# Reading order of VectorE's 32x32 transpositions, of a weight and of an activation tile

**Profiler page.** How to read it: one execution, slowest core, us unless ns; L and a number is a source line. 1 busy time by engine, 2 the same in 40 slices (tenths; PEclk the granted TensorE clock), 3 DMA queues, 4 the chain that set the end, 5 groups by cost and what they waited for, 6 DMA issues and landing times.

```text
span 1382.1 us, 23111 instructions
## 1 busy us (share of the span) xinstructions
PE 1223.1 (88%) x6284; PEld 1065.7 (77%) x6285; DVE 1071.5 (78%) x675; ACT 287.7 (21%) x288; POOL 400.9 (29%) x168
## 2 busy tenths in 40 slices
PE   0599899998889995989899989999997996999886
PEld 0488898888889995868788868888886875878775
DVE  7797479884677554999988999895959959959970
ACT  1332222222222221111112111122111121121111
POOL 5044434444434442212222122222221220221220
PEclk9999999999999998999999999999998998999998
DMA  6256766778876664967666676575856656665421
GB/s 155 64 181 204 230 198 209 231 216 247 248 215 218 233 218 138 234 163 177 169 169 162 163 178 169 148 195 129 194 134 158 167 138 154 164 152 148 119 69 41
DMA packets 154808, 238.35 MB, mean 172 GB/s; under 512 B 14098, under 2 KB 112530, under 8 KB 154770
## 3 DMA queue, kind: packets, MB, share of 16 engines
q1 hardware_dynamic: 90866, 134.60, 37.3%
q10 hardware_dynamic: 63904, 103.31, 25.8%
HBM read 170.46 MB, written 70.03 MB: 174 GB/s over the span
## 4 chain that ended last, share of the span: by engine, by line
issue 71%; POOL 19%; DVE 4%; PE 3%; DVEq 1%; DMA 1%; POOLq 0%; ACT 0%; ACTq 0%; SPq 0%
POOL x_in L370 12%; POOL u_split L384 6%; PE prod_ps L1078 3%; DVE wt L825 2%; DVE wt L821 1%; DMA x_dram<-x_in 0%; PE prod_ps L1014 0%; DVEq L915 0%; DVE turned L816 0%; POOL big L360 0%; DMA x_in<-in_x_dram 0%; DVEq L896 0%; DVE raw L814 0%; POOL big L359 0%; POOL big L363 0%
## 5 line engine op out<-in xcount | busy, mean ns | idle before, releaser
L1078 PE MATMUL prod_ps<-wt,u_split 128*128 x3312 | 772.0, 396 | 58.9 <-DVE wt L825 42.0
L1078 PEld LDWEIGHTS prod_ps<-wt,u_split 128*128 128x128 f32 x3312 | 633.4, 192 | 197.2 <-issue 64.3
L1014 PE MATMUL prod_ps<-t_split,u_split 128*128 128x400 f32 (+7 forms) x2304 | 383.2, 324 | 15.8 <-DVE u_split L788 15.4
L1014 PEld LDWEIGHTS prod_ps<-t_split,u_split 128*128 128x128 f32 x2304 | 369.0, 193 | 30.2 <-DVE u_split L788 20.3
L384 POOL TENSOR_TENSOR u_split<-plain,u_split 128x1024 fp32r<-128x1024 f32 x69 | 169.3, 2453 | 646.3 <-ACT u_split L495 646.3
L370 POOL TENSOR_TENSOR x_in<-x_in,y 128x1024 f32<-128x1024 f32 x63 | 210.2, 3337 | 290.0 <-DVE y L796 290.0
L816 DVE STREAM_TRANSPOSE turned<-raw 128x2048 f32<-128x2048 f32 x64 | 262.8, 4107 | 2.2
L825 DVE TENSOR_TENSOR wt<-turned,wt 128x2048 f32 (+1 forms) x64 | 232.4, 3631 | 9.0 <-DVE wt L821 9.0
L889 DVE STREAM_TRANSPOSE plain<-xn 128x1024 f32<-128x1024 f32 x69 | 146.0, 2117 | 92.8 <-POOL u_split L384 86.6
L502 ACT COPY res<-prod_ps 128x1024 f32<-128x1024 f32 x69 | 70.1, 1016 | 489.1 <-issue 309.0
L796 DVE SCALAR_TENSOR_TENSOR y<-step_row,len_f,prod_ps 128x912 f32<-128x912 f32 x64 | 74.3, 1161 | 125.8 <-PE prod_ps L1014 125.7
(11 more groups left out here) (158 smaller groups left out, 123.4 us busy)
## 6 DMA issues: line engine op xcount, KB each, us to landing
raw<-in_L_cond_weight_dram SPq DMA_DIRECT2D x256, 256.0 KB, 4.8
xn<-x_dram ACTq DMA_DIRECT2D x138, 256.0 KB, 2.8
out_dram<-res ACTq DMA_DIRECT2D x138, 256.0 KB
x_in<-in_x_dram SPq DMA_DIRECT2D x64, 512.0 KB, 4.1
strip<-kpad_dram SPq DMA_DIRECT2D x64, 512.0 KB, 4.7
x_dram<-x_in ACTq DMA_DIRECT2D x64, 512.0 KB, 3.9
kpad_dram<-kmat SPq DMA_DIRECT2D x4, 64.0 KB, 3.6
c_sb<-in_L_cond_C_dram SPq DMA_DIRECT2D x1, 32.0 KB, 2.2
```

What stands on the lines that cost most here:

```text
L1014: ins = T.matmul(acc[:, lo:hi], u[:, lhs, m, :], t[:, rhs, lo - P * m:hi - P * m], start=(m == 0 and (lhs, rhs) == (0, 0)), stop=last, ski ...
L1078: ins = T.matmul(prod_ps[:, s, HALF * half:HALF * half + HALF], u_split[s][:, lhs, c, :], wt[:, bass.ds(at_buf + at_w, HALF)], start=(c == ...
```

**Starting point.**

| | before |
|---|---|
| median of 3 executions | 1382.3 us (1381.92 to 1383.4) |
| span of the profiled execution | 1382.1 us |
| TensorE matmuls, busy | 1223.1 us, 88% |
| VectorE busy | 1071.5 us, 78% |
| weight transposition, L816 | 64 x 4107 ns = 262.8 us |
| tile transposition, L889 | 69 x 2117 ns = 146.0 us |
| weight low part, L825 | 64 x 3631 ns = 232.4 us |
| matmuls of stage two, L1078 | 3312, first at 552.2 us, last at 1369.1 us |
| idle time of TensorE just before L1078 | 58.9 us |

**Reference program.**

```python
# L0: K is made from log_dt, C, log_A_real, A_imag; n = 2 * L, L = 1024
y = irfft(rfft(u, n=n) * rfft(K, n=n)[None], n=n)[..., :L]
y = y + u * D[:, None]
x = x + y * (arange(L)[None, :] < length[:, None])[:, None, :]
# L1: weight is (16, 1024, 1024)
w = weight[adapter_ids]
x = x + einsum('bsi,boi->bso', x, w)
```

**Change tried.** The inner order of the reads is changed in both transpositions. A block of 256 neighbouring elements was read as 32 rows of 8, so that one 32x32 block takes every eighth element; it is now read as 8 groups of 32 neighbouring elements. The order of the writes stays. The input features then lie on the partitions in another order, the same one for weight and tile, so the products sum the same terms.

```diff
@@ matrix_piece, turn
                 V.transpose(turned[:, :, :].rearrange("p c (o r) -> p o c r", r=32),
-                            rp.rearrange("p o (r c) -> p o c r", c=CH)).then_inc(raw_used, 1)
+                            rp.rearrange("p o (c r) -> p o c r", c=CH)).then_inc(raw_used, 1)
@@ tile_turn
             V.transpose(plain[:, :].rearrange("p (c o r) -> p o c r", c=CH, r=32),
-                        xn[s][:, :].rearrange("p (o r c) -> p o c r", c=CH, r=32)).then_inc(tile_turned, 1)
+                        xn[s][:, :].rearrange("p (o c r) -> p o c r", c=CH, r=32)).then_inc(tile_turned, 1)
```

**After the run.** The kernel now needs 4.4% less time.

The changed kernel takes 1320.57 us (median of 4 executions, 1314.4 to 1323.59) against 1382.11 us (4 executions): a ratio of 0.9559, 95% interval 0.9527 to 0.9591, or 61.5 us less. The profiled executions span 1382.1 and 1318.4 us. All five engines run the same instructions in the same order as before.

What follows compares the result with a forecast made beforehand. VectorE was taken to bound stage two's tile steps with a weight piece, with TensorE the limit afterwards. Stage two's 57 us and stage one's about 3 us gave 1382 - 60 = 1322 us, between 1308 and 1350.

Steps and rivals of the forecast that it cites:

- VectorE sets the pace of steps with a piece: Stage two: weight transpositions start 12.46 us apart against TensorE's 10.8 us per tile; TensorE waits 42.0 us for the low part.
- The transpositions of a weight piece and of a tile become 2.3 and 1.2 us: VectorE's two transpositions: reading in order shortens 4.10 us to 2.3 and 2.10 us to 1.2.
- The 32 bytes between elements are the reason: Reads of both transpositions: the 32-byte stride causes 2.0 ns per element, against 1.1 ns for a subtraction reading in order.
- Only part of the VectorE time counts, since TensorE takes over at 10.8 us: Stage two: steps fall below TensorE's 10.8 us per tile, TensorE becomes the limit, and saved VectorE time counts only partly.
- The new step is 12.46 - 1.8 - 0.9 = 9.8 us: Stage two tile step with a weight piece: the two transpositions save 1.8 and 0.9 us, from 12.46 to 9.8 us.
- Stage two keeps a floor of 69 x 10.8 = 745 us, and 15 us above it: Stage two, 817 us: 72 us above the 745 us floor; 15 us stay for two-tile matrices and entry, 57 us go.
- Stage one gains 3 us: Stage one: seven pieces stretch a head a little, so faster transpositions save about 3 us.
- The rival, that nothing gets shorter and the reads meet GpSimd worse: Both transpositions: rate independent of stride, in-order reads meet GpSimd or writes worse, about 1390 us; chance of slower 0.07.

**Why the prediction was right.**

The time is 61.5 us shorter because VectorE no longer paces stage two. Before, a tile step that carried a weight piece took 12.46 us of VectorE's time against 10.8 to 10.9 us of TensorE's, and TensorE idled 45.3 us between the matmuls of that stage; after, it idled 6.3 us, and the same 3312 matmuls were busy for 756.2 us instead of 772.0 us, in part because TensorE's granted clock was 0.50 for a while behind a wait (10 matmuls in 3.9 us behind one of 8.06 us, against 19 in 4.1 us at clock 1.00). These two make 54.8 us of the 63.7 us between the two profiled executions.

*VectorE sets the pace of steps with a piece.* Right. With the transpositions as before and GpSimd's subtraction cut to 32 of 1024 columns, so that VectorE's subtraction of the weight's low part took 2.29 us instead of 4.4 us, the kernel took 1333.9 us instead of 1381.1 us: shortening another part of the step brings time back too.

*The transpositions of a weight piece and of a tile become 2.3 and 1.2 us.* Right, 2.31 and 1.23 us instead of 4.11 and 2.12 us. The estimate came from a subtraction of as many elements that took 2.29 us undisturbed.

*The 32 bytes between elements are the reason.* Right in kind, and the runs say where it begins: with every second element read (8 bytes) the weight transposition also took 2.31 us, with every fourth (16 bytes) 3.84 us, with every eighth 4.10 us. The Trainium skill, page "SBUF — State Buffer", section "Door 1: The DMA port swizzle", speaks of 16-byte lines with a penalty for each access that crosses to a new one; these durations agree with at least two elements per line being enough. The same passage can be read as making four fp32 elements of distance free, and at 16 bytes the measured 3.84 us decides against that. Also, the Trainium skill, page "Vector Engine (DVE) Microarchitecture Reference", section "3.8 The reshape front-end and per-opcode configuration", calls the transposition "Pipelined to sustain one element per cycle per lane"; the measured 2311 ns for 2048 elements, 1.13 ns per element, against 1.12 ns for the undisturbed subtraction, fits an engine that transposes at its plain pace; how many cycles that is, no run here shows. The prediction took the distance for the whole reason. Of the 4.10 us at 32 bytes, 0.26 us go with a busy TensorE: while TensorE stood still the same transposition took 3.84 us.

*Only part of the VectorE time counts, since TensorE takes over at 10.8 us.* Right, and this made the size right: 175.8 us of transposition time went and 61.5 us came out. With the weight transposition alone read in order the kernel was 48.1 us faster and with the tile transposition alone 34.1 us, 82 us if they are added. TensorE's matmuls made up 56% of the chain of work that ended last, where they had been 3%.

*The new step is 12.46 - 1.8 - 0.9 = 9.8 us.* Mis-sized, without harm, since TensorE's 10.8 us is the longer one either way. It kept the subtraction of the weight at the 4.45 us that it takes beside GpSimd. In fact it fell from a mean of 3631 to 2581 ns, since VectorE reaches it at another moment. A step of the after trace holds 0.48 + 2.31 + 1.25 + 1.23 + 2.29 = 7.6 us of VectorE's work. A part came back elsewhere: the cast beside GpSimd took 2.39 us at 994.75 us, and its mean rose from 1.20 to 1.31 us; the addition of the identity took up to 2.50 us, and its mean rose from 0.55 to 0.73 us. The subtraction lost 67.2 us in all, and these two gained 6.8 and 11.7 us.

*Stage two keeps a floor of 69 x 10.8 = 745 us, and 15 us above it.* The size is right, 762.1 us and so 17 us above, but the make-up is not, and that 15 and 17 us lie so close is luck. The prediction counted there a wait of 13.6 us at the entry of the stage. That wait lies ahead of the first matmul and so outside the 817 us between first and last matmul that the prediction had compared with the floor. What stands above the floor is 6.3 us of waits for the weight, at the matrices with few tiles, and 11 us in which TensorE was busy for longer than the floor has it: the first 19 us of the stage ran at a granted clock of 0.89, and other tiles took 10.9 rather than 10.8 us (three steps from 699.81 to 732.52 us).

*Stage one gains 3 us.* Not settled. It ended 8.8 us earlier, while TensorE's waits for VectorE in its convolutions fell from 15.4 to 9.9 us. But its end also moves without the change: in the profiled executions of four kernels that all have the fast weight transposition, stage two began at 536.5, 543.4, 547.8 and 554.7 us, and the wait for the rows of x there lay between 21.2 and 30.6 us. The 5.5 us of waits are what the change can be given: in these four kernels they are 8.4 to 9.9 us, in the four with a slow weight transposition 12.7 to 16.9 us.

*The rival, that nothing gets shorter and the reads meet GpSimd worse, for about 1390 us.* It did not happen: the weight transposition kept its 2.31 us beside GpSimd, and the subtraction of the weight overlapped with GpSimd's in 19 of 64 cases instead of 43, which made it 1.05 us shorter on average.

**What to carry to other kernels.**

Before a VectorE instruction with a rearranged operand is taken as it is, compare its nanoseconds per element with an instruction that reads in order: 2.0 against 1.1 ns was the whole hint here, and changing the order of a summed dimension on both operands added no instruction. Size the gain by the engine that takes over, not by the busy time that goes; two halves of such a change, each measured alone, can gain more in sum than both together. And when one engine's step gets shorter, read again which instructions now run beside each other, since that shift took 67 us of busy time off one group of VectorE's instructions here and put 19 us on two others.

**What the runs showed of the hardware.**

- 32x32 transposition of fp32 in VectorE, 2048 elements per partition: 2311 ns with elements 4 or 8 bytes apart, 3839 ns at 16 bytes, 4104 ns at 32 bytes. At 4 and 8 bytes all 64 durations lie within 6 ns; at 16 bytes they spread from 3804 to 3921 ns and at 32 bytes from 3843 to 4297 ns.
- At 32 bytes the length goes with TensorE: 3843 ns while TensorE stood still (2 cases), 3929 to 3939 ns beside it at a granted clock of 0.50 (4 cases), 4066 to 4170 ns beside it at 1.00 in stage two (48 cases), up to 4297 ns in stage one. At 16 bytes it hardly does (3804 ns beside a still TensorE, 3807 to 3909 ns beside a busy one at 1.00), and at 4 bytes not at all (2311 to 2316 ns at either clock). What passes between the two engines was not tested.
- VectorE's subtraction with two SBUF operands of 2048 elements (the weight's low part) takes 2.29 us alone and 4.45 us when GpSimd's 2.39 us subtraction began 0.1 us earlier; with GpSimd's instruction cut to 0.25 us, none of 64 took over 2310 ns. The Trainium skill, page "SBUF — State Buffer", section "Who interferes with whom", has such a pair share a read port so that the later one waits for the whole of the earlier one; an estimate by that rule, 2.29 + 2.39 - 0.1 = 4.58 us, is close to the 4.45 us measured.
- The fp32 cast of 2048 elements likewise took 2.39 us beside GpSimd and 1.2 us alone, and the addition of the identity up to 2.50 us instead of 0.48; with GpSimd's instruction cut short no cast took over 1.27 us and no such addition over 0.49 us. The transposition beside GpSimd (709.34 us) kept its 2.31 us.

```profile
993.65 2.40 POOL L384 TENSOR_TENSOR u_split<-plain,u_split 128x1024 fp32r<-128x1024 f32 x1 [8.57 <-ACT u_split L495]
994.75 2.39 DVE L821 CAST wt<-turned 128x2048 f32 x1 [0.21 <-DVE turned L816]
```
